# The tail of a batched attention kernel: products in parts around waits, work moved between ScalarE, VectorE and GpSimd

### Which function is being tuned?

```python
# residual 1: a gated linear map, the same for all items but for a row
u = gelu(cond @ W_proj + b_proj)
x = x + (u @ W_u)[:, None, :] + einsum('bnd,dc->bnc', x, W_e)
# residual 2: differential attention of x (X2) and the broadcast row (X1)
Q2 = x @ Wq2 + bq2; K2 = x @ Wk2 + bk2; V = concat([X1e, x]) @ Wv + bv
A = softmax(Q2 @ K2.T / 16) - alpha * softmax(Q1 @ K1.T / 16)   # Q1, K1 of X1: uniform rows
x = x + A @ V
```

### What does the change do?

It acts behind the loop alone, on items 28 to 31. `mix` of 28 is parted: one half of the output's columns ahead of t of 31, the other behind the transposes of 30. `mix` of 30 is parted around the transposes of 31, and in `mix` of 31 the high parts of both halves stand ahead of the low ones. A 30 is normalised half on ScalarE and half on VectorE and has buffers of its own (`a_h` and `a_l` have a third). The high part of A 29 is copied by GpSimd in place of ScalarE. The last output is made by ScalarE (first half) and VectorE (second half); for the second half the product goes to `t_ps`, and the rows of x, kept in `xw_last`, are added with the output's row. `o_sb` has 4 buffers in place of 3, and the store of item 31's first half is issued by ScalarE, that of the second by SyncE.

```diff
     VN, VS = D + 2, D + P
-    NX, NO, NP, NV = 4, 3, 4, 4
+    NX, NO, NP, NV = 4, 4, 4, 4
     QB = P // 32
...
         a_nat = sb("a_nat", [P, 2, ST, S])
-        a_h = sb("a_h", [P, 2, ST, S], F32R)
-        a_l = sb("a_l", [P, 2, ST, S], F32R)
+        a_h = sb("a_h", [P, 3, ST, S], F32R)
+        a_l = sb("a_l", [P, 3, ST, S], F32R)
         o_sb = sb("o_sb", [P, NO, DT, S])
+        xw_last = sb("xw_last", [P, S])
...
         av_done, o_done = sem("av_done"), sem("o_done")
+        xw_kept = sem("xw_kept")
         o_by_act, o_last = sem("o_by_act"), sem("o_last")
...
             load_keys(BY_DMA - 1)
-            for i in range(B - 4, B - 3):
-                store_out(i)
+            store_out(B - 4)
             for i in range(B - 3, B - 1):
...
             sp.wait_ge(o_last, 1)
-            sp.dma_start(out[B - 1][:, 0, :], o_sb[:, (B - 1) % NO, 0, :]).then_inc(o_stored[(B - 1) % NO], 16)
+            sp.dma_start(out[B - 1][:, 1, :], o_sb[:, (B - 1) % NO, 1, :]).then_inc(o_stored[(B - 1) % NO], 16)
             for n in range(NO):
...
                     a_low(j - 4)
-            for i in range(B - 4, BY_DMA):
-                a_low(i)
+            a_low(B - 4)
+            i = B - 3
+            pool.wait_ge(a_loaded[i % 2], 16 * QB * (i // 2 + 1))
+            pool.wait_ge(av_done, i - 1)
+            pool.wait_ge(a2_done, 1)
+            nc.gpsimd.tensor_tensor(a_h[:, i % 2].rearrange("p k (s b j) -> p (k s) b j", s=ST, b=QB), keys_of(i),
+                                    zeros[:].rearrange("p k (s b j) -> p (k s) b j", s=ST, b=QB), ALU.add).then_inc(ah_done, 1)
+            a_low(B - 3)
...
+                pe.wait_ge(a2_done, 1)
                 pe.wait_ge(a_done, 1)
...
                 for s in range(ST):
-                    pe.wait_ge((a_done, a2_done)[s], (2, 1)[s])
+                    pe.wait_ge((a_done, a2_done)[s], 2)
                     for k in range(ST):
...
-                n, m = i % 2, i % NV
+                n, m = 2 if i == B - 2 else i % 2, i % NV
                 pe.wait_ge(vl_done, i + 1)
...
                 last.then_inc(av_done, 1)
+            def half(i, t):
+                n, m = 2 if i == B - 2 else i % 2, i % NV
+                c0 = slice(t * P, (t + 1) * P)
+                dst = t_ps[:, 1, :] if (i, t) == (B - 1, 1) else o_ps[:, i % NP, t, :]
+                return dst, ([(v_h[:, m, k, c0], a_h[:, n, k, :]) for k in range(ST)]
+                             + [(v_l[:, m, k, c0], a_h[:, n, k, :]) for k in range(ST)]
+                             + [(v_h[:, m, k, c0], a_l[:, n, k, :]) for k in range(ST)])
+            def half_mix(i, t):
+                dst, terms = half(i, t)
+                pe.wait_ge(vl_done, i + 1)
+                pe.wait_ge(ah_done, i + 1)
+                split_product(dst, terms[0:4], start=False)
+                if i < BY_DMA:
+                    pe.wait_ge(al_done, i + 1)
+                else:
+                    pe.wait_ge(al2_done, 1)
+                return split_product(dst, terms[4:6], start=False)
+            def mix_around_transposes(i):
+                dst, terms = half(i, 1)
+                split_product(dst, terms[0:2], start=False)
+                last_transposes(i + 1)
+                split_product(dst, terms[2:6], start=False).then_inc(av_done, 1)
+            def last_mix(i):
+                pe.wait_ge(vl_done, B)
+                pe.wait_ge(ah_done, B)
+                pe.wait_ge(ah2_done, 1)
+                pe.wait_ge(al2_done, 1)
+                for t in range(DT):
+                    dst, terms = half(i, t)
+                    split_product(dst, terms[0:4], start=(t == 1))
+                pe.wait_ge(al2_done, 2)
+                for t in range(DT):
+                    dst, terms = half(i, t)
+                    split_product(dst, terms[4:6], start=False).then_inc(av_done, 1)
...
             scores(B - 2)
+            half_mix(B - 4, 0)
             queries(B - 1)
...
             scores(B - 1)
-            mix(B - 4)
             transposes(B - 2)
+            half_mix(B - 4, 1).then_inc(av_done, 1)
             mix(B - 3)
-            last_transposes(B - 1)
-            mix(B - 2)
-            mix(B - 1)
+            half_mix(B - 2, 0)
+            mix_around_transposes(B - 2)
+            last_mix(B - 1)
...
             x1_high(B - 1)
+            act.wait_ge(x1l_done, B)
+            copy(xw_last[:], o_ps[:, (B - 1) % NP, 1, :]).then_inc(xw_kept, 1)
             exponent(B - 2)
...
             act.wait_ge(rden_done, B - 1)
-            for s in range(ST):
-                last = activation(a_nat[:, 0, s, :], e_nat[:, s, :], ACT.Identity, bias=neg_alpha_p1[:, B - 2:B - 1],
-                                  scale=r_den[:, s:s + 1])
-            last.then_inc(a_done, 1)
+            activation(a_nat[:, 0, 0, :], e_nat[:, 0, :], ACT.Identity, bias=neg_alpha_p1[:, B - 2:B - 1],
+                       scale=r_den[:, 0:1]).then_inc(a_done, 1)
             v_high(B - 1)
-            a_high(B - 3)
+            act.wait_ge(at_done, 1)
+            act.wait_ge(ah_done, B - 2)
+            copy(a_h[:, 2], t_ps[:]).then_inc(ah_done, 1)
+            def output(i, t):
+                return activation(o_sb[:, i % NO, t, :], o_ps[:, i % NP, t, :], ACT.Identity, bias=rowT[:, t, i:i + 1])
+            act.wait_ge(a2_done, 1)
             exponent(B - 1)
...
                        scale=r_den[:, 0:1]).then_inc(a_done, 1)
-            act.wait_ge(at_done, 1)
-            copy(a_h[:, (B - 2) % 2], t_ps[:]).then_inc(ah_done, 1)
+            i = B - 3
+            act.wait_ge(av_done, i + 1)
+            act.wait_ge(o_stored[i % NO], 16 * (i // NO))
+            output(i, 0)
             act.wait_ge(at_done, 2)
             copy(a_h[:, (B - 1) % 2, 0, :], last_ps[0]).then_inc(ah_done, 1)
-            for i in range(B - 3, B - 1):
-                act.wait_ge(av_done, i + 1)
-                act.wait_ge(o_stored[i % NO], 16 * (i // NO))
-                for t in range(DT):
-                    last = activation(o_sb[:, i % NO, t, :], o_ps[:, i % NP, t, :], ACT.Identity, bias=rowT[:, t, i:i + 1])
-                last.then_inc(o_by_act, 1)
-            act.wait_ge(o_last, DT)
-            act.dma_start(out[B - 1][:, 1, :], o_sb[:, (B - 1) % NO, 1, :]).then_inc(o_stored[(B - 1) % NO], 16)
+            output(i, 1).then_inc(o_by_act, 1)
+            i = B - 2
+            act.wait_ge(av_done, i + 1)
+            act.wait_ge(o_stored[i % NO], 16 * (i // NO))
+            output(i, 0)
+            output(i, 1).then_inc(o_by_act, 1)
+            i = B - 1
+            act.wait_ge(av_done, i + 1)
+            act.wait_ge(o_stored[i % NO], 16 * (i // NO))
+            output(i, 0).then_inc(o_by_act, 1)
+            act.wait_ge(o_by_act, 3)
+            act.dma_start(out[i][:, 0, :], o_sb[:, i % NO, 0, :]).then_inc(o_stored[i % NO], 16)
...
             denominator(B - 2)
+            dve.wait_ge(rden_done, B - 1)
+            ts(a_nat[:, 0, 1, :], e_nat[:, 1, :], r_den[:, 1:2], neg_alpha_p1[:, B - 2:B - 1], ALU.mult, ALU.add).then_inc(a2_done, 1)
             t_low(B - 1)
+            v_low(B - 1)
             maximum(B - 1)
             exponent_bias(B - 1)
-            v_low(B - 1)
-            output(B - 4)
+            dve.wait_ge(ah_done, B - 1)
+            tt(a_l[:, 2], t_ps[:], a_h[:, 2].bitcast(F32), ALU.subtract).then_inc(al2_done, 1)
+            def half_output(i, t):
+                return ts(o_sb[:, i % NO, t, :], o_ps[:, i % NP, t, :], rowT[:, t, i:i + 1], None, ALU.add)
+            i = B - 4
+            dve.wait_ge(av_done, i + 1)
+            dve.wait_ge(o_stored[i % NO], 16 * (i // NO))
+            half_output(i, 0)
             denominator(B - 1)
...
             ts(a_nat[:, 1, 1, :], e_nat[:, 1, :], r_den[:, 1:2], neg_alpha_p1[:, B - 1:B], ALU.mult, ALU.add).then_inc(a2_done, 1)
-            dve.wait_ge(ah_done, B - 1)
-            tt(a_l[:, (B - 2) % 2], t_ps[:], a_h[:, (B - 2) % 2].bitcast(F32), ALU.subtract).then_inc(al2_done, 1)
+            half_output(i, 1).then_inc(o_done, 1)
             dve.wait_ge(at_done, 2)
+            dve.wait_ge(av_done, B - 2)
             nc.vector.tensor_copy(a_h[:, (B - 1) % 2, 1, :], last_ps[1]).then_inc(ah2_done, 1)
...
             i = B - 1
-            dve.wait_ge(av_done, B)
+            dve.wait_ge(av_done, B + 1)
+            dve.wait_ge(xw_kept, 1)
             dve.wait_ge(o_stored[i % NO], 16 * (i // NO))
-            for t in range(DT):
-                ts(o_sb[:, i % NO, t, :], o_ps[:, i % NP, t, :], rowT[:, t, i:i + 1], None, ALU.add).then_inc(o_last, 1)
+            stt(out=o_sb[:, i % NO, 1, :], in0=t_ps[:, 1, :], scalar=rowT[:, 1, i:i + 1], in1=xw_last[:],
+                op0=ALU.add, op1=ALU.add).then_inc(o_last, 1)
...
```

### Where does the old version spend its time?

How to read it: one execution, slowest core, us unless ns; L and a number is a source line. 1 busy time by engine, 2 the same in 40 slices (tenths; PEclk the granted TensorE clock), 3 DMA queues, 4 the chain that set the end, 5 groups by cost and what they waited for, 6 DMA issues and landing times.

```text
span 246.7 us, 5498 instructions
## 1 busy us (share of the span) xinstructions
PE 241.3 (98%) x2003; PEld 239.3 (97%) x2003; DVE 162.8 (66%) x385; ACT 155.6 (63%) x400; POOL 119.3 (48%) x102
## 2 busy tenths in 40 slices
PE   7999999999999999999999999999999999999994
PEld 6899999999999999999999999999999999999994
DVE  2266777766676677666667766676677666666664
ACT  4545566667766566677666667766666677665673
POOL 2471466555446665544566644445665444462220
PEclk9999999999999999999999999999999999999999
DMA  6900434355542554555453454553544455433204
GB/s 208 370 26 0 132 103 161 125 168 172 150 149 77 170 165 151 172 170 170 128 168 97 159 155 151 171 149 116 157 155 143 146 163 172 129 127 118 98 28 144
DMA packets 32714, 35.26 MB, mean 143 GB/s; under 512 B 4016, under 2 KB 19632, under 8 KB 32688
## 3 DMA queue, kind: packets, MB, share of 16 engines
q1 hardware_dynamic: 32256, 34.75, 44.5%
q10 hardware_dynamic: 432, 0.17, 0.3%
HBM read 18.65 MB, written 16.25 MB: 141 GB/s over the span
## 4 chain that ended last, share of the span: by engine, by line
PE 96%; DMA 1%; DVE 1%; issue 0%; DVEq 0%; SPq 0%
PE o_ps L284 37%; PE v_ps L284 19%; PE s_ps L284 19%; PE t_ps L284 18%; PE o_ps L278 1%; DMA we_in<-in_we_rows 1%; PE v_ps L407 1%; PE s_ps L278 1%; DVE w_l L636 0%; PE v_ps L362 0%; DVE x_l L629 0%; DVE w_h L626 0%; DVE o_sb L751 0%; PE t_ps L352 0%; DVE we_in L631 0%
## 5 line engine op out<-in xcount | busy, mean ns | idle before, releaser
L251 POOL TENSOR_TENSOR a_l<-a_keys,a_h 128x512 fp32r<-128x512 f32 x30 | 38.7, 1289 | 101.6 <-ACT a_h L494 101.6
L499 ACT ACTIVATE e_nat<-s_ps,exp_bias 128x256 f32<-128x256 f32 x64 | 29.8, 470 | 66.9 <-DVE exp_bias L609 66.9
L263 POOL TENSOR_TENSOR x_h<-x_col,zeros 128x512 fp32r<-128x512 f32 x31 | 40.1, 1292 | 14.2 <-DMA x_col<-in_x_columns 7.4
L595 DVE STREAM_TRANSPOSE a_blocks<-a_cut 128x512 f32<-128x512 f32 x30 | 21.3, 712 | 34.9 <-ACT a_cut L509 34.9
L265 POOL TENSOR_TENSOR x_l<-x_col,x_h 128x512 fp32r<-128x512 f32 x31 | 40.4, 1304 | 2.4
L509 ACT ACTIVATE a_cut<-e_nat,neg_alpha_p,r_den 128x256 f32<-128x256 f32 x60 | 32.8, 594 | 7.1 <-DVE r_den L613 7.1
L575 DVE SCALAR_TENSOR_TENSOR x_l<-o_ps,rT,x_h 128x256 fp32r<-128x256 f32 x64 | 28.0, 480 | 13.5 <-ACT x_h L479 13.5
L582 DVE SCALAR_TENSOR_TENSOR t_l<-t_ps,h0T,t_h 128x256 fp32r<-128x256 f32 x64 | 28.1, 480 | 2.0 <-ACT t_h L485 1.8
L479 ACT ACTIVATE x_h<-o_ps,rT 128x256 fp32r<-128x256 f32 x64 | 26.9, 472 | 3.2 <-PE o_ps L284 1.4
L485 ACT ACTIVATE t_h<-t_ps,h0T 128x256 fp32r<-128x256 f32 x64 | 26.1, 457 | 1.4 <-PE t_ps L284 1.4
L284 PE MATMUL v_ps<-wv_h,x_h 128*128 128x258 f32 x128 | 26.2, 286 | 0.2
(11 more groups left out here) (104 smaller groups left out, 516.4 us busy)
## 6 DMA issues: line engine op xcount, KB each, us to landing
x_col<-in_x_columns SPq DMA_DIRECT2D x32, 256.0 KB, 3.1
out<-o_sb SPq DMA_DIRECT2D x31, 256.0 KB, 3.4
a_dram<-a_blocks SPq DMA_DIRECT2D x30, 256.0 KB, 2.2
a_keys<-a_dram SPq DMA_DIRECT2D x120, 64.0 KB, 2.0
wv_in<-in_wv_rows SPq DMA_DIRECT2D x2, 256.0 KB, 5.9
wk2T_in<-in_wk_columns SPq DMA_DIRECT2D x1, 257.0 KB, 4.9
we_in<-in_we_rows SPq DMA_DIRECT2D x1, 256.0 KB, 3.3
wp_in<-in_wp_rows SPq DMA_DIRECT2D x1, 256.0 KB, 3.5
```

What stands on the lines that cost most here:

```text
L251: nc.gpsimd.tensor_tensor(a_l[:, i % 2].rearrange("p k (s b j) -> p (k s) b j", s=ST, b=QB), keys_of(i), a_h[:, i % 2].bitcast(F32).rearra ...
L263: nc.gpsimd.tensor_tensor(x_h[:, j % 2], x_col[:, j % NX], zeros[:], ALU.add).then_inc(xh_done, 1)
L499: last = activation(e_nat[:, s, :], s_ps[:, s, :], ACT.Exp, bias=exp_bias[:, s:s + 1], accum_out=den[:, s:s + 1])
```

### How fast was the old version?

| what | value |
|---|---|
| median of 3 runs | 248.85 us (248.45 to 253.37) |
| the profiled execution's own time | 249.08 us |
| its span | 246.7 us |
| TensorE (PE) busy | 241.3 us, 98% |
| VectorE (DVE) busy | 162.8 us, 66% |
| ScalarE (ACT) busy | 155.6 us, 63% |
| GpSimd (POOL) busy | 119.3 us, 48% |
| chain that ended last | PE 96%, DMA 1%, DVE 1% |
| granted TensorE clock in the tail | 1.00 |

### What happened to the run time?

New time over old: 0.9969, so close to no change.

The changed kernel takes 247.86 us (247.68 to 248.16), the kernel before 248.56 us beside it. The ratio is 0.9969, 95% interval 0.9960 to 0.9977: 0.77 us less, with 0.57 to 0.99 as the interval's ends. The ratio counts fast runs alone and is not the quotient of the medians, which are 0.70 us apart. The profiled execution of the changed kernel took 248.16 us, at the upper end of its runs; its span is 246.3 us where that of before was 246.7.

A forecast was written before the change was run, and what follows sets the result against it. TensorE was taken to set the tail's end, followed by VectorE and the last store. 0.8 + 0.4 − 0.1, about 1.1 us less than 248.85, and perhaps 0.2 more, gave 247.6 us, range 246.8 to 248.8.

The forecast's parts named there:

- The early half fills waits without pushing the scores of 31 back: Ahead of t, v and scores of 31: half of A v 28 fills some 0.7 us; scores still end near 236.7.
- A 31 comes no earlier and no later: Softmax of item 31 in the tail: the exponent and A 31 still come near 239.9 us.
- "about 0.8 us" of holes: TensorE's t, v and scores of 31: 5.05 us against 4.23, the rest waiting and refilling, counted as 0.8 us gained.
- the parting of A v 30: Mix 30 placed around the transposes in the tail: perhaps 0.2 us more gained.
- "0.1 to 0.2 us" of uncovered copying of the transposed A 31: Ahead of TensorE's last product: some 0.1 to 0.2 us of this copying stays uncovered.
- The low part of A 29, with both steps on GpSimd, arrives ahead of its use: GpSimd's copy and 1.28 us difference for A 29: ready about 238.0, for a product that asks at 238.5.
- Output on two engines: Behind the last matmul: one piece of 0.48 us replaces 0.88, gaining 0.4; closer stores may take back 0.1.
- The way to slower: In-order engines: late GpSimd copy or VectorE's longer list delays A 31 by 1.5 us or more; about 249.3 us.

### Why was the prediction right, and where a step of it failed?

The forecast was 247.6 us, 1.1 to 1.3 us below before, with a range of 246.8 to 248.8. Measured were 247.86 us against 248.56, ratio 0.9969 (0.9960 to 0.9977). Direction and range held, but that says less than it seems. The range also holds the unchanged kernel's 248.56 us. And the forecast was counted from a median of 248.85 us, 0.29 above the one measured beside the changed kernel: this offset hides half of the miss in the gain, of which 0.7 to 0.8 us came in place of 1.25.

**The main cause.** A v 28 is here the product of item 28's attention matrix with its v, 12 matmuls. The end hangs on item 31: its scores, softmax, transposes, the copies of the transposed A, its last product. Before, 12 matmuls of A v 30 stood behind the transposes of 31. Half of A v 28 was moved up into waits ahead of the scores of 31, so eight of those 12 matmuls could go ahead of the transposes. From the scores of 31 to the last matmul's end the time fell from 8.56 to 8.09 us, 0.47. Eight matmuls are 0.94 us (8/12 of 1.41); about 0.4 of it was lost again, as an uncovered wait ahead of the last product. With the early half alone put back behind the transposes of 30 it was 8.84 and the kernel took 248.41 us. The other source is the last output on two engines, which sent the last store 0.93 - 0.53 = 0.40 us sooner, of which about 0.15 went back in the stores. Together 0.47 + 0.25 = 0.72 us by the traces, against 0.77 measured by the ratio and 0.70 by the medians.

- **The early half fills waits without pushing the scores of 31 back.** Right. They start 4.96 us behind the scores of 30 in both kernels, with six more matmuls between.
- **A 31 comes no earlier and no later.** Right. Its transposes start 5.03 us behind the scores before and 5.07 after.
- **The three products t, v and scores of 31 take 5.05 us where 4.23 would do; these "about 0.8 us" of holes, once half of A v 28 fills them, are time won.** This step failed. A filled hole moves work; it wins time only if later work takes its place ahead of the next event that cannot move. The kernel before with the early half alone took 249.09 us, no less than before: TensorE waited 0.76 us for A 31. Taken out of the full change it costs TensorE 0.75 us (8.84 against 8.09) and the kernel 0.55 (248.41 against 247.86), since there work of A v 30 had taken its place. The two work only together, and together gave 0.47 us. The prediction added 0.2 us for the parting of A v 30 on top of the holes, which counts the same gain twice.
- **"0.1 to 0.2 us" of uncovered copying of the transposed A 31 ahead of the last product.** Mis-sized, and left out of the sum, which took the 0.8 us of holes in full. TensorE's last matmul ahead of it begins at about 240.75 and the next at 241.27; at the usual distance of 0.12 us (twelve in 1.41) that is 0.4 us lost. The copy took 0.42 us, and 0.25 us more passed from its end to the matmul that waited. With four matmuls of A v 30 left out behind the transposes, the kernel took 247.93 us and the wait grew from 0.25 to 0.72: from the scores of 31 on this is a chain of waits, which more filling cannot shorten.
- **The parting of A v 30 around the transposes, worth perhaps 0.2 us.** By itself it is worth more: with its four matmuls put ahead of the transposes the last matmul ended 0.41 us later, and the kernel took 248.25 us. It matters since A 31 is ready (239.78) just as the transposes begin (239.93).
- **The low part of A 29, with both steps on GpSimd, arrives ahead of its use.** Right: 237.54 against 238.47. It was not needed. With the copy of the high part back on ScalarE the kernel took 247.77 us.
- **Output on two engines, 0.4 us, of which 0.1 goes back in the stores.** Right: 0.40 us at the issue. With both halves on VectorE the kernel took 248.29 us. Back went about 0.15: from the last issue to the end 2.36 to 2.38 us as a rule with the halves sent together, 2.18 to 2.23 with one behind the other.
- **The way to slower: A 31 delayed by 1.5 us through a late copy on GpSimd or VectorE's longer list.** It did not come. The normalising of A 31 starts 4.28 us behind its scores before (235.03 to 239.31) and 4.32 after (234.86 to 239.18).

Not tried by themselves: A 30 normalised on two engines, the fourth output buffer, and the order of parts in the last product. For the first the trace of before makes a gain unlikely: ScalarE alone had A 30 ready at 235.95 (234.85 + 1.10), 0.92 us behind the start of the scores of 31, and the transposes of 30 begin 1.51 us behind it in the changed kernel (234.86 to 236.37).

### What carries over to other kernels?

Where a tail ends in a chain of short steps on several engines, find its fixed points first (here A 31, ready 4.9 us behind the start of its scores) and count the busiest engine's work on either side of each. Filling a hole pays what it lets pass from behind the next fixed point to ahead of it, and no more; the parts of such a change are not to be priced one by one and added. Put the remaining work under the steps of the chain, and stop once the engine waits for the chain.

### What did the runs show of the hardware?

The tail is far steadier than the whole: in four kernels with the same order of products (the changed one, the one with the last output on VectorE, the one with A 29 copied by ScalarE, the one with four matmuls left out) the start of the scores of 31 and the last matmul's end lie 8.08 to 8.09 us apart, while the runs of the changed kernel scatter by 0.5 us and those of most others by more. A change of 0.4 us was seen in the tail's distances where the interval of the ratio left it open.

Two stores of 128 KB issued 0.24 us apart landed after 1.7 us (the first) and 1.9 us (the second), where two issued 0.4 to 0.5 us apart took 1.7 each. In the profiled execution of the changed kernel they took 1.9 and 2.3, and the span ended 2.82 us behind the last issue; the stores of items 29 and 30 took longer there too, 3.1 to 3.2 us against 2.0 to 2.4 before, and the data of item 30 ran into that of the last two:

```profile
GB/s 0 115 295 410 377 410 328 82 33 16 229 393 410 393 344 311 99 279 377 352 312 361 320 107 25 25 25 0 0 0 0 0 0 0 0 0 0 0 0 0
```

This is the DMA view of the changed kernel from 242 to 247 us in 40 slices: the bursts of item 30 and of item 31 with no empty slice between them, and a trickle of 25 GB/s in three slices behind. None of the six experiments shows these long landings, so they are not put down to the change. The Trainium skill (DMA: Bandwidth & Descriptors, section on the anatomy of one DMA) gives about 2.0 us fixed plus the bytes at 436 GB/s, as a fit for transfers issued by GpSimd. That would be an estimate of 2.3 us for 128 KB; the 1.7 us measured for stores issued by SyncE and ScalarE are less, and decide here. The section puts most of the fixed part behind the last byte. The trace shows otherwise for these stores. This is what the kernel with the last output on VectorE alone moved from 242 to 247 us, in slices of 0.125 us:

```profile
GB/s 0 0 16 344 426 344 377 393 312 344 410 360 393 377 99 0 0 0 0 106 336 336 238 99 319 369 254 41 0 0 0 0 0 0 0 0 0 0 0 0
```

Its first 128 KB store was issued at 243.61, its bytes moved from about 244.4 to 244.9, and it landed at 245.3 (243.61 + 1.7): about 0.8 us ahead of the first byte and 0.4 behind the last.
